# A mixture-of-experts tail: the final sum in seven uneven pieces in place of four equal groups

**Profiler page.** The page is one execution under the profiler, slowest core; times in us unless marked ns, Lnnn a source line. Parts: engine busy times, 40 slices in busy tenths (PEclk is TensorE's granted clock), DMA queues, the critical chain, the costliest instruction groups (busy, mean ns, idle before and its releaser), DMA issues.

```text
span 175.9 us, 3561 instructions
## 1 busy us (share of the span) xinstructions
PE 122.1 (69%) x791; PEld 100.8 (57%) x791; DVE 123.4 (70%) x498; ACT 72.1 (41%) x230; POOL 96.4 (55%) x118
## 2 busy tenths in 40 slices
PE   0003473956948968585996999999999999994000
PEld 0001223826916826573785698888888888892000
DVE  1898999699999589868457745666677776751084
ACT  2015261372165006027444266566666565662000
POOL 5778787000067667537726777776464646466000
PEclk9999999995696596567599999999999999999555
DMA  4311119250051144134223213443321011100594
GB/s 112 90 45 47 45 45 205 96 181 0 6 192 63 45 88 171 45 82 106 62 76 91 78 49 105 121 110 106 85 62 39 24 32 36 41 30 14 150 398 168
DMA packets 13429, 15.57 MB, mean 89 GB/s; under 512 B 3019, under 2 KB 9429, under 8 KB 13410
## 3 DMA queue, kind: packets, MB, share of 16 engines
q1 hardware_dynamic: 9458, 8.17, 17.7%
q0 software_dynamic: 2784, 5.28, 9.3%
q10 hardware_dynamic: 1168, 1.90, 3.1%
HBM read 9.53 MB, written 6.27 MB: 90 GB/s over the span
## 4 chain that ended last, share of the span: by engine, by line
PE 36%; DVE 7%; DMA 3%; issue 3%; DVEq 1%; POOL 1%; POOLq 0%; ACT 0%; ACTq 0%
PE bank L1078 9%; PE bank L1064 9%; PE bank L1054 8%; PE bank L1044 5%; PE bank L1080 3%; DMA yres<-results 2%; DVE ysum L754 2%; DVE res L757 2%; DMA results<-ysb,dest 1%; POOL results L365 1%; DVE act_h L679 1%; PE bank L927 1%; DVEq L665 1%; PE bank L950 1%; DVE arg L560 0%
## 5 line engine op out<-in xcount | busy, mean ns | idle before, releaser
L354 POOL DMA_INDIRECT sorted_rows<-rows,slot x32 | 34.3, 1072 | 34.0 <-DVE slot L581 25.0
L679 DVE SCALAR_TENSOR_TENSOR act_h<-bank,w1b,sil 128x128 f32<-128x128 f32 x78 | 23.7, 346 | 11.9 <-PE bank L1064 11.8
L668 DVE COPY w1b<-w_sb 128x516 f32 x39 | 20.6, 527 | 14.6 <-DVE act_h L679 7.4
L365 POOL DMA_INDIRECT results<-ysb,dest x22 | 21.6, 983 | 16.6 <-ACT ysb L862 15.9
L1064 PE MATMUL bank<-xT,w1b 128*128 128x128 f32 x156 | 25.0, 284 | 1.5 <-DVE act_h L679 1.4
L1078 PE MATMUL bank<-w_sb,act_h 128*128 x156 | 25.2, 285 | 0.5 <-issue 0.3
L850 ACT ACTIVATE sil<-bank,w1b 128x128 f32<-128x128 f32 x78 | 24.4, 364 | 0.9 <-PE bank L1054 0.9
L1054 PE MATMUL bank<-xT,w1b 128*128 128x128 f32 x156 | 24.5, 280 | 0.0
L841 ACT COPY xT<-bank 128x128 f32<-128x128 f32 x39 | 10.4, 265 | 31.4 <-PE bank L1044 29.5
L1054 PEld LDWEIGHTS bank<-xT,w1b 128*128 128x128 f32 x156 | 22.8, 207 | 0.2
L1064 PEld LDWEIGHTS bank<-xT,w1b 128*128 128x128 f32 x156 | 21.3, 198 | 2.0 <-DVE act_h L679 2.0
(11 more groups left out here) (217 smaller groups left out, 218.6 us busy)
## 6 DMA issues: line engine op xcount, KB each, us to landing
w_sb<-w_all SPq DMA_DIRECT2D x8, 386.0 KB, 4.0
xt<-sorted_rows SPq DMA_DIRECT2D x39, 65.0 KB, 1.9
yres<-results SPq DMA_DIRECT2D x4, 256.0 KB, 4.7
yres<-results ACTq DMA_DIRECT2D x4, 256.0 KB, 5.1
sorted_rows<-pad SPq DMA_DIRECT2D x1, 520.0 KB, 5.8
sorted_rows<-rows,slot POOLq DMA_INDIRECT x32, 2.6
out<-res SPq DMA_DIRECT2D x2, 256.0 KB, 2.6
out<-res ACTq DMA_DIRECT2D x2, 256.0 KB, 2.2
```

Source lines behind the costliest of these rows:

```text
L354: gp.indirect_dma_start(sorted_rows[:, :], bass.IndirectOffsetOnAxis(ap=slot[:, k, t:t + 1], axis=0), rows[:, k, t, :], None).then_inc(s_s ...
L365: gp.indirect_dma_start(results[:, :], bass.IndirectOffsetOnAxis(ap=target, axis=0), ysb[i][:, :], None, bounds_check=bound, oob_is_err=Fa ...
L668: v.tensor_copy(w1b[i % 4][:, :], w_sb[:, bass.ds(at, W1)]).then_inc(s_wb, 1)
L679: v.scalar_tensor_tensor(act_h[i % 2][:, q], ps_l[sides(i)][:, q], w1b[i % 4][:, 2 * HID + 2 + c:2 * HID + 3 + c], sil[i % 2][:, q], ALU.a ...
```

**Timings so far.**

| what | value |
|---|---|
| median of 3 runs | 179.14 us (179.14, 177.27, 179.75) |
| profiled execution: its time | 177.62 us |
| profiled execution: its span | 175.9 us |
| VectorE busy | 123.4 us (70%) |
| TensorE busy | 122.1 us (69%) |
| last scatter of results issued by GpSimd | 161.66 us |
| first load of `yres` issued | 163.77 us |
| last addition begins | 172.69 us, 0.69 us long |

**Computes.**

```python
h = tok_embedding(x) + positions                       # 2048 tokens x 128
h = h + gelu(ssm(layernorm(h)))                        # diagonal linear recurrence
# mixture of experts, top 2 of 8
logits = layernorm(h) @ router_w.T + router_b
topk_val, topk_idx = top_k(logits, 2)
weights = softmax(topk_val)
y_e = (silu(h1) * h2) @ fc2_w[e].T + fc2_b[e]          # h1, h2 = split(layernorm(h) @ fc1_w[e].T + fc1_b[e])
out = h + sum over the two chosen e of weights[e] * y_e
```

**Change tried.** The tail is cut into seven pieces, each a part of one group: rows 0, 1 and 2 to 3 of group 0, then groups 1 and 2 whole, then rows 0 to 1 and 2 to 3 of group 3. Each piece has its own pair of loads (14 in place of 8), its own semaphore and its own pair of additions (14 in place of 8), and waits for the piece before. The stores of groups 0, 1 and 2 stay whole; group 3 is stored in two halves, one on each queue (5 stores in place of 4).

```diff
--- before.py
+++ after.py
@@ -56,6 +56,9 @@
 MIXED = 8
 
 
+PIECES = [(0, 0, 1), (0, 1, 2), (0, 2, 4), (1, 0, 4), (2, 0, 4), (3, 0, 2), (3, 2, 4)]
+
+
 def chunk_of(i):
     return max(c for c in range(len(CHUNKS) - 1) if CHUNKS[c] <= i)
 
@@ -221,7 +224,7 @@
         s_sil = sem("s_sil"); s_a = sem("s_a"); s_op = sem("s_op"); s_oe = sem("s_oe")
         s_gt = sem("s_gt"); s_gw = sem("s_gw")
         s_ys = sem("s_ys")
-        s_yl = [sem(f"s_yl{g}") for g in range(NG)]; s_fin = sem("s_fin"); s_out = sem("s_out")
+        s_yl = [sem(f"s_yl{n}") for n in range(len(PIECES))]; s_fin = sem("s_fin"); s_out = sem("s_out")
 
         block = ctx.enter_context(nc.Block())
         out_rows = out.rearrange("b s d -> (b s) d")
@@ -270,12 +273,16 @@
                     load(i, held[i - lo] if i < lo + AHEAD else tile_row(i))
 
             sp.wait_ge(s_ys, 16 * NTILES)
-            for g in range(NG):
-                sp.dma_start(yres[:, 0, GT * g:GT * g + GT, :], group_rows(results, g * GW)).then_inc(s_yl[g], 16)
-            for g in range(0, NG, 2):
-                sp.wait_ge(s_fin, g + 1)
-                sp.dma_start(group_rows(out_rows, g * GW), res[:, GT * g:GT * g + GT, :]).then_inc(s_out, 16)
-            sp.wait_ge(s_out, 16 * NG)
+            for piece, (g, j0, j1) in enumerate(PIECES):
+                sp.dma_start(yres[:, 0, GT * g + j0:GT * g + j1, :],
+                             group_rows(results, g * GW)[:, j0:j1, :]).then_inc(s_yl[piece], 16)
+            sp.wait_ge(s_fin, 3)
+            sp.dma_start(group_rows(out_rows, 0), res[:, 0:GT, :]).then_inc(s_out, 16)
+            sp.wait_ge(s_fin, 5)
+            sp.dma_start(group_rows(out_rows, 2 * GW), res[:, 2 * GT:3 * GT, :]).then_inc(s_out, 16)
+            sp.wait_ge(s_fin, 7)
+            sp.dma_start(group_rows(out_rows, 3 * GW)[:, 2:4, :], res[:, 3 * GT + 2:4 * GT, :]).then_inc(s_out, 16)
+            sp.wait_ge(s_out, 16 * 5)
 
         @block.gpsimd
         def _(pool):
@@ -746,15 +753,16 @@
                 if i == 4:
                     late_table()
 
-            for g in range(NG):
-                dve.wait_ge(s_yl[g], 32)
-                q = slice(GT * g, GT * g + GT)
-                if g >= 1:
-                    dve.wait_ge(s_fin, g)
-                step(v.tensor_tensor(ysum[:, :], yres[:, 0, q, :].rearrange("p j d -> p (j d)"),
+            for piece, (g, j0, j1) in enumerate(PIECES):
+                dve.wait_ge(s_yl[piece], 32)
+                q = slice(GT * g + j0, GT * g + j1)
+                part = ysum[:, 0:(j1 - j0) * D]
+                if piece >= 1:
+                    dve.wait_ge(s_fin, piece)
+                step(v.tensor_tensor(part, yres[:, 0, q, :].rearrange("p j d -> p (j d)"),
                                      yres[:, 1, q, :].rearrange("p j d -> p (j d)"), ALU.add))
                 e = res[:, q, :].rearrange("p j d -> p (j d)")
-                v.tensor_tensor(e, e, ysum[:, :], ALU.add).then_inc(s_fin, 1)
+                v.tensor_tensor(e, e, part, ALU.add).then_inc(s_fin, 1)
 
         @block.scalar
         def _(act):
@@ -879,11 +887,13 @@
             keep(NTILES - 1)
 
             act.wait_ge(s_ys, 16 * NTILES)
-            for g in range(NG):
-                act.dma_start(yres[:, 1, GT * g:GT * g + GT, :], group_rows(results, TOKENS + g * GW)).then_inc(s_yl[g], 16)
-            for g in range(1, NG, 2):
-                act.wait_ge(s_fin, g + 1)
-                act.dma_start(group_rows(out_rows, g * GW), res[:, GT * g:GT * g + GT, :]).then_inc(s_out, 16)
+            for piece, (g, j0, j1) in enumerate(PIECES):
+                act.dma_start(yres[:, 1, GT * g + j0:GT * g + j1, :],
+                              group_rows(results, TOKENS + g * GW)[:, j0:j1, :]).then_inc(s_yl[piece], 16)
+            act.wait_ge(s_fin, 4)
+            act.dma_start(group_rows(out_rows, GW), res[:, GT:2 * GT, :]).then_inc(s_out, 16)
+            act.wait_ge(s_fin, 6)
+            act.dma_start(group_rows(out_rows, 3 * GW)[:, 0:2, :], res[:, 3 * GT:3 * GT + 2, :]).then_inc(s_out, 16)
 
         @block.tensor
         def _(pe):
```

**Estimate beforehand.** After the last scatter, the first load pair and then VectorE alone were taken as the bound. Terms of 1.0 us earlier, 1.2 later and 0.2 earlier came to nothing: 179.0 us predicted, range 177.2 to 180.2, within 2% at 0.97.

**Effect.** Run time went up by 1.0%.

The changed kernel is slower by 1.0%: 180.54 us median of 25 runs (178.32 to 182.39) against 179.11 us of 25 runs before (176.39 to 180.26), a ratio of 1.010 with a 95% interval of 1.0058 to 1.0142. The profiled execution took 180.49 us, with a span of 178.7 us. Each ratio in this document leaves out the executions that lie more than 1.5% above the fastest of their own kernel, so it can be lower than the ratio of the medians.

What follows compares the result with a forecast made beforehand.

Steps and rivals of the forecast that it cites:

- VectorE stays the later one from the first piece on: In the tail: with pieces landing at 0.33 us per row, VectorE never waits again; last addition near 173.6 us, against 173.38.
- The sum: Over the tail: 1.0 us earlier start, 1.2 us later additions, 0.2 us earlier store, giving nothing within half a microsecond.
- VectorE's first addition: Start of the tail: a first piece of a quarter of the bytes lands about 1 us earlier, near 166.4 us.
- The 128x128 addition: VectorE in the tail: some 290 ns each, from about 157 ns fixed and 1.05 ns an element.
- More instructions: VectorE in the tail: seven pieces take 7.2 us where four groups take 6.0 us, 1.2 us more.
- The last store: End of the tail: it carries 128 KB in place of 256 KB and may save 0.2 to 0.3 us.
- The rival that came true: Tail loads: VectorE waits again, 1 to 2 us more, 180.5 us; slower by over 2% was given 0.02.
- the first, short runs of 512 B and 1 KB: Tail loads: 512 B and 1 KB pieces move much more slowly than the 2 KB ones; no separate size.
- The second reason, the issues: Load queues in the tail: 14 issues at 0.43 us each hold the last loads back.

**Why the prediction was wrong.**

The prediction had the change come out level, at 179.0 us with a range up to 180.2; it took 180.54 us, 1.0% slower (0.6 to 1.4%).

**The step that failed: "VectorE stays the later one from the first piece on".** In the tail VectorE adds the loaded results group by group, 512 KB each, and the change cuts group 0 into pieces of one, one and two of its four rows, and the last group into halves. The sum took the seven pieces to land one after the other at 0.33 us per row of the partition, the rate of 400 GB/s read from the middle of the old loads, so that the loads would never again be waited for. VectorE did wait again: it stood still for another 0.91 and 1.83 us in one trace of the changed kernel, and for 1.43 and 0.44 us in a second one. **These waits, 1.9 to 2.7 us where the sum had none, are the main cause of the loss.** In the first trace the last addition ended 3.07 us later, counted from the first issue: 2.74 us of waits and 1.14 us of more instructions, less 0.81 us of earlier start. In the second it was 1.8 us: 1.87 of waits and 1.15 of instructions, less 1.2. The waits came because the small loads at the head of the queues delay what stands behind them. Group 0 (512 KB in both halves together) was complete 3.6 us after the first issue in the kernel before and 5.0 us (168.93 - 163.88) and 5.2 us in the changed one. This holds across all the runs: with group 0 cut it took 5.0 to 5.6 us in six traces, with group 0 loaded whole 3.5 to 4.1 us in five. Fourteen loads with everything else as before made the tail 1.5 us longer without one addition more. With group 0 loaded whole inside the full change the later waits were gone, and the ratio was 1.003 (0.999 to 1.008) in place of 1.011 (1.006 to 1.017).

**What the delay does to the sum.** After the last rows of group 0 have landed, VectorE still has three two-row pieces and two four-row ones ahead of it, 5.8 us (169.38 to 175.62, less the wait of 0.44). Landed at 5.2 us, that gives 11.0 us, where the kernel before ended at 9.6. The first piece came 0.8 to 1.2 us earlier, but the engine was through with two small pieces long before the next rows had landed, and stood still.

**The other terms held.** VectorE's first addition was put about 1 us earlier: 0.81 and 1.2 measured. The 128x128 addition was put at 290 ns from two other shapes: 291 ns. More instructions were put at 1.2 us: 1.14 in the changed kernel, and with the eight loads of before and the fourteen additions of the change the last addition ended 1.27 us later, and the tail was 0.9 us longer once the smaller last store had given back 0.4. By the Trainium skill, VectorE: DVE Perf Modes, section "The TRN2 errata — SBUF-src ops pay a fixed extra latency per instruction", an fp32 addition of N elements takes (N+151)/0.96 ns; an estimate from it is 291, 424 and 691 ns for 128, 256 and 512 elements. The traces agree, with 291 to 292, 424 to 426 and 691 to 693. The last store was put 0.2 to 0.3 us shorter: from the last addition to the end it was 2.1 us in place of 2.5, a little more than that.

**The rival that came true, and the part of it that did not.** The prediction had named, as the strongest way to end slower, small loads that move more slowly so that VectorE waits again, at 180.5 us. That is what came. Of the two reasons given there the first, short runs of 512 B and 1 KB, was not needed for it: with the loads cut by partitions into the same byte counts, all in 2 KB runs, group 0 was as late (5.0 us) and the first 3 us moved 150 GB/s against 180 before. That the time met the rival's 180.5 us is in part luck.

The second reason, the issues, holds for a part, and at the head of the queue, not for the last loads. Each issue takes its queue 0.34 to 0.45 us there, so with group 0 cut its third load leaves 0.9 us after the first. In the kernel whose loads alone were cut it then landed after 4.14 us, where the whole group had been issued first and landed after 3.59 us: 0.9 us of later issue and 0.55 us of longer landing make the 1.5 us by which group 0 was late. Whether those bytes would have landed sooner if issued sooner was not tried. For group 1, for which the changed kernel waited 1.83 us, the issues are the smaller part: its load left ScalarE's queue 1.37 us after the first issue and was in flight for 6.37 us. The change had seven issues on each of two queues, 3.5 us in all, and not fourteen one after the other.

**How the loss is split.** At 0.9 us in the tail the extra additions would also have made the kernel slower by themselves, and with group 0 loaded whole inside the change the spans stayed 1.0 us above before at either level of the granted TensorE clock, near 0.87 (the higher) and near 0.84 (the lower) of full speed. The earlier start was to pay for them, and would have, had the later rows kept up. Against the kernel with group 0 loaded whole the full change was 1.4 us slower at the higher clock and 0.4 at the lower, so by the times the share of the front loads is known only roughly. The tail was 2.7 and 1.5 us longer in the two traces of the changed kernel, about 2.1 in the mean, which fits the 1.0% (1.8 us; the medians are 1.4 us apart). Halving the last group alone, with its loads, additions and store, gave a ratio of 1.001 (0.994 to 1.008): the loss comes with the cut of group 0. Cut alone, with its additions, that group gave a ratio of 1.006 (1.000 to 1.012), a tail 1.7 us longer, and spans 1.4 us longer in the eight executions at the lower clock but only 0.6 in the three at the higher.

**What stays open.** Why small loads at the head drain slowly is not shown. In the two stretches of 3 us after the first issue the changed kernel's DMA engines were busy for 0.55 and 0.88 of the time in place of 0.65 and 1.05 and moved 140 and 286 GB/s in place of 180 and 403: they were busy for less of the time, and also moved less while busy. The issues alone don't explain the second stretch, as the last of the seven loads of each queue starts its issue 2.8 us after the first. By the Trainium skill, DMA: Bandwidth & Descriptors, section "Why a DMA increments its semaphore by 16 and not by 1", a load is carried by up to 16 engines that finish independently, and it has landed only when all are through. No run here separates the engines, so whether one of them fell behind is a guess. What the mere number of loads costs is open too: fourteen with the whole groups first had group 0 at 3.6 us and a tail only 0.4 us longer, but a ratio of 1.011 (1.006 to 1.016). At the lower clock its spans were 0.9 us above before (178.1 us in five executions, 177.2 in four), and with the small ones first 1.7 us.

**What to carry to other kernels.**

A first load cut small does arrive sooner, but ask when the *next* bytes arrive: here the first quarter of a group won 0.8 to 1.2 us and the whole group lost 1.5, of which 0.9 went with its last part being issued third. The steady rate of large loads in flight says nothing about the first microseconds, in which even whole loads moved only 180 GB/s of the later 403; price small loads at the head by that stretch. And where an engine works without a gap after its first wait, splitting its work adds fixed costs to the very chain that sets the end: the split pays only if the earlier start is larger than they are *and* the following pieces keep up.

**What the runs showed of the hardware.**

Splitting a 512 KB pair of loads at the head of two idle queues into 64, 64 and 128 KB loads put its completion from 3.5 to 4.1 us to 5.0 to 5.6 us, in short runs or in 2 KB runs alike, while the first small load landed after 2.4 to 2.8 us. The same small loads behind 1 MB of whole ones did no such harm to what stood ahead of them (3.6 us).

One issue of a load took a queue 0.43 to 0.47 us at the median of each kernel, and single ones up to 0.99 us where five or more followed each other.

Executions of one kernel fell into two levels of the mean granted clock: before, with spans of 175.2 to 177.1 us at 0.856 to 0.876 (12 executions) and 176.8 to 178.7 at 0.836 to 0.839 (10). A difference of 1% between two kernels is no larger than this step, and needs executions at the same clock, or the part of the trace where the change acts.
